# One edit in four places of a fused stencil and masked-pooling kernel: three small products ahead of the constants, the first running sums moved on GpSimd, and VectorE's branch moved behind the last output

## The chip, the cores and the metric

The kernel runs on one core of a Trainium2 chip. The metric is the device time of one execution in microseconds (us), the median of several runs; less is better. The engines are TensorE (PE in the profile, its weight loads PEld), VectorE (DVE), ScalarE (ACT), GpSimd (POOL) and SyncE (SP), each with an instruction stream of its own; they meet by semaphores.

## The reference

Two sequences (batch 2) of 2048 rows and 512 columns in float32 go through two steps; after each the result is added to `x`.

```python
# step 1: a stencil, with one zX, zY, zR per batch entry
lap_x = left - 2.0 * y + right        # within a row, reflected at the edges
lap_y = above - 2.0 * y + below       # between rows, reflected
du_dt = zX * lap_x + zY * lap_y + zR * y * (1.0 - y)
x = x + du_dt
# step 2: masked softmax pooling over the rows
scores = tanh(hidden @ W1 + b1) @ v                    # hidden is x
mask = l <= j, l >= j or l != j by the entry's type 0, 1 or 2
p = softmax(where(mask, scores, -1e30)) over l
x = x + (p @ hidden) / count(mask)
```

Where both types are 0 and the sum of |v| is at most 20, running sums without a maximum do (the short way); the kernel decides that on the device, by a flag, and has a general way too. In the profiled execution the short way ran.

## The kernel before

Rows are cut into 33 tiles of 128 rows, of which neighbours share two; one pair p of tiles (17 pairs, the last a single tile) is one step of the stencil. For each pair:

- SyncE loads it into `xin` (four slots). For the pairs in `ASIDE` (3, 5 and all later ones) it also loads the rows above and below, shifted, into `ab` (`load_near`).
- GpSimd sums the left and right neighbours into `lr` (`left_right`) and, for the pairs in `ASIDE`, those above and below into `sq` (`above_below`). Both together are `local(p)`.
- For the pairs 0, 1, 2 and 4 TensorE forms the vertical part and the diagonal with a tridiagonal matrix `tri` (`stencil_first`, `stencil`), and ScalarE squares x. For the pairs in `ASIDE` ScalarE forms the factor of x instead (`factor_of_x`).
- VectorE adds all up into `X1` (`evict_first`, `evict`): two operations of 128x1024 for a pair with `tri`, three for one in `ASIDE`.

The pooling goes by groups k of four tiles (8 groups, and the last tile by itself). TensorE turns the four tiles (`turn`) into `tps`, ScalarE keeps them as `x1T`, TensorE multiplies them with W1 (`w1_product(k)`), ScalarE takes the tanh (`tanh(k)`), TensorE the scores, ScalarE their exponentials e (`exp(k)`). GpSimd adds the exponentials up from group to group in `cs` (`sums(k)`, two operations on two columns). TensorE forms from these the running lengths (`lengths(k)`, which waits for e and for the first of the two sums), ScalarE multiplies them by the counts (`counted`), VectorE takes the reciprocals (`factors`). ScalarE scales the mask by e into `M` (`weights`); TensorE multiplies each tile with it (`pooled(j)`) into one of two banks of U, ScalarE copies the first row of the bank to the next tile (`carry`), and VectorE adds the scaled bank and `X1` into `outs` (`output(j)`), which SyncE stores. From the third tile on `pooled(j)` waits until output j-2 has left the same bank (`s_o`).

The order of the work is written out by hand for each engine. Around the change it is this.

*The start.* GpSimd sets `one` and `unit`, a row of 128 ones on one partition. TensorE waits for `one` and runs two products on constants only to be warm (`warm(512, 320)`), then takes the product of `unit` and `zrow` (the six z values on one partition), which spreads them over 128 partitions as `zall` in PSUM; then `warm(384)`, and then `stencil_first`, which waits for the first `tri`. VectorE waits for `zall`, copies it to `z`, forms the diagonal `cdia` of the matrix in two operations (-2 zX - 2 zY + zR; `constants`), and builds `tri` for batch entry 0 in two operations on 128x128 (`tridiagonal(0)`). After that come `nzR` (minus zR), `diagonals` (the same with 1 more, as ScalarE wants it) and `tridiagonal(1)`.

*GpSimd's queue.* Behind the first four pairs it takes `local(5)`, `sums(0)`, `local(6)`, then for every further k `local(2k+5)`, `sums(k)`, `local(2k+6)`.

*VectorE's end.* `decision` sets a flag by the types and the sum of |v|. VectorE loads the flag into a register (L1006) and branches (L1007): if the short way doesn't suffice it runs `ending`, `types` and `general`, a body of some 420 instructions, else `ending` alone. `ending` holds the outputs from number 24 on, the last factors and `output_last`. With the data at hand the short way suffices, and the branch is taken to the part behind that body. ScalarE makes the same branch behind its last store (L577, L578), over a body of some twenty instructions.

## Time and profile before

| what | us |
|---|---|
| median of 3 runs | 109.55 |
| lowest and highest of the runs | 109.37 and 111.6 |
| the profiled execution's own time | 110.53 |
| its span, from the first instruction to the last | 108.8 |
| TensorE busy in it | 100.7 (93%) |
| VectorE busy | 88.8 (82%) |
| ScalarE busy | 75.9 (70%) |
| GpSimd busy | 69.4 (64%) |

The profile shows one execution. Its span leaves out 1.7 us of the time measured for the same execution. Times in rows are microseconds from the span's start, unless marked ns. L12 is line 12 of the kernel. A row of the view in order of time has the start, the duration, the engine, the line, the operation, what is written from what, the size, and how many like instructions were put together (x4); in brackets stands how long the engine had been idle before it and what is taken to have released it. TensorE multiplies float32 in two passes, each with its own weight load and its own record.

### The profile page before, as it was taken

The page shows a single profiled execution, that of the slowest core. Times are in us where ns is not written, and L with a number is a line of the kernel's source. Part 1 is how long each engine was busy: PE and PEld are TensorE (multiplying, and loading weights), DVE is VectorE, ACT ScalarE, POOL GpSimd, SP SyncE. Part 2 cuts the span into 40 slices and gives each one's busy share as a digit, 9 for nine tenths or more (in the row PEclk, how much of TensorE's full clock was granted, in tenths as well). Part 3 has the DMA queues.
Part 4 walks back from the last instruction along what each step waited for, and adds up shares of the span by engine and source line. Part 5 has one row for each costly group of instructions (what it writes and reads, how often), then busy time and mean ns, then how long its engine had stood idle before and what let it go on. Part 6 is the DMA issues. An engine that isn't in the chain of part 4 may idle for free. (4 is left out here: it accounts for less than half of the span.)

```text
span 108.8 us, 1751 instructions
## 1 busy us (share of the span) xinstructions
PE 100.7 (93%) x416; PEld 59.5 (55%) x416; DVE 88.8 (82%) x129; ACT 75.9 (70%) x171; POOL 69.4 (64%) x87
## 2 busy tenths in 40 slices
PE   6999999998999998999899999998999899978950
PEld 3433658684575467546654675565556554644430
DVE  4669699878979999999999999999999678056680
ACT  1625757948789498859885987698679793557610
POOL 5799989989997995899499949993900100010000
PEclk9999999999999999999999999999999999999999
DMA  0989999999999999999999999841423254025574
GB/s 24 279 280 329 394 380 377 391 386 388 382 386 386 387 366 392 384 385 386 390 381 385 392 401 382 326 166 43 153 76 114 63 169 151 3 64 189 186 228 146
DMA packets 16928, 30.16 MB, mean 277 GB/s; under 512 B 1866, under 2 KB 2380, under 8 KB 16916
## 3 DMA queue, kind: packets, MB, share of 16 engines
q1 hardware_dynamic: 16860, 29.97, 76.9%
q14 instruction: 9, 0.07, 0.2%
q8 instruction: 3, 0.05, 0.2%
q10 hardware_dynamic: 56, 0.07, 0.2%
HBM read 21.64 MB, written 8.39 MB: 276 GB/s over the span
## 5 line engine op out<-in xcount | busy, mean ns | idle before, releaser
L1114 PE MATMUL U<-X,M 128*128 128x512 f32 x60 | 28.9, 601 | 1.2 <-ACT M L446 0.8
L1057 PE MATMUL hps<-x1T,W1s 128*128 128x512 f32 (+1 forms) x72 | 29.6, 554 | 0.3 <-ACT x1T L403 0.3
L630 POOL TENSOR_TENSOR sq<-ab 128x1024 f32<-128x1024 f32 (+1 forms) x13 | 29.6, 2279 | 0.4 <-DMA ab<-in_x 0.4
L623 POOL TENSOR_TENSOR lr<-xin 128x1020 f32<-128x1020 f32 (+1 forms) x16 | 29.3, 1833 | 0.0
L846 DVE SCALAR_TENSOR_TENSOR outs<-U,fac,X 128x512 f32<-128x512 f32 x30 | 21.4, 747 | 8.8 <-ACT X L467 6.4
L394 ACT ACTIVATE xps<-xin,cdia,nzR 128x1024 f32<-128x1024 f32 (+1 forms) x12 | 14.1, 1172 | 9.4 <-DVE X L787 9.4
L1046 PE MATMUL tps<-ident,X 128*128 128x128 f32 x132 | 17.6, 276 | 1.6 <-DVE X L787 1.5
L1046 PEld LDWEIGHTS tps<-ident,X 128*128 128x128 f32 x132 | 14.9, 142 | 7.3 <-issue 3.7
L1057 PEld LDWEIGHTS hps<-x1T,W1s 128*128 128x128 f32 x72 | 13.0, 190 | 10.8 <-issue 10.0
L467 ACT ACTIVATE X<-U 1x512 f32<-1x512 f32 x30 | 16.7, 578 | 3.1 <-PE U L1114 2.8
L675 POOL TENSOR_TENSOR cs<-cs,e 128x2 f32<-128x2 f32 x16 | 3.1, 192 | 24.7 <-ACT e L423 23.6
L403 ACT ACTIVATE x1T<-tps 128x512 f32<-128x512 f32 x33 | 17.7, 587 | 1.4 <-PE tps L1046 1.4
L787 DVE SCALAR_TENSOR_TENSOR X<-lr,z,xps 128x1024 f32<-128x1024 f32 (+1 forms) x14 | 17.4, 1243 | 0.5
L776 DVE SCALAR_TENSOR_TENSOR xps<-sq,z,xps 128x1024 f32<-128x1024 f32 (+1 forms) x12 | 14.9, 1245 | 0.4
L773 DVE TENSOR_TENSOR xps<-xps,xin 128x1024 f32<-128x1024 f32 (+1 forms) x12 | 14.2, 1184 | 1.1 <-ACT xps L394 0.6
L1114 PEld LDWEIGHTS U<-X,M 128*128 128x128 f32 x60 | 10.0, 189 | 8.8 <-issue 4.7
L1072 PEld LDWEIGHTS hps<-vb,hT 128*128 128x128 f32 x64 | 8.4, 192 | 3.8 <-issue 3.8
L446 ACT ACTIVATE M<-maskT,e 128x128 f32<-128x128 f32 x32 | 10.3, 388 | 0.0
L1072 PE MATMUL hps<-vb,hT 128*128 128x1 f32 x64 | 7.6, 240 | 0.0
L412 ACT ACTIVATE hT<-hps,vb 128x512 f32<-128x512 f32 x8 | 5.4, 672 | 2.5 <-PE hps L1057 2.5
L1126 PE MATMUL hps<-one 128*128 128x512 f32 (+2 forms) x6 | 4.8, 937 | 1.0 <-POOL one L637 1.0
L382 ACT ACTIVATE sq<-xin 128x1024 f32<-128x1024 f32 x3 | 3.2, 1052 | 2.2 <-DMA xin<-in_x 2.1
(121 smaller groups left out, 85.9 us busy)
## 6 DMA issues: line engine op xcount, KB each, us to landing
ab<-in_x SPq DMA_DIRECT2D x48, 256.0 KB, 5.1
out<-outs SPq DMA_DIRECT2D x32, 252.0 KB
xin<-in_x SPq DMA_DIRECT2D x30, 256.0 KB, 5.2
xin<-in_x SPq DMA_DIRECT2D x2, 252.0 KB
W1s<-in_L_cond_W SPq DMA_DIRECT2D x1, 256.0 KB, 5.7
xin<-in_x SPq DMA_DIRECT2D x2, 66.0 KB
ab<-in_x SPq DMA_DIRECT2D x2, 66.0 KB
ab<-in_x SPq DMA_DIRECT2D x2, 64.0 KB
```

Source lines behind the costliest of these rows:

```text
L403: nc.scalar.activation(x1T[:, k % 2, :, b * P:(b + 1) * P], tps[:, i % 2, :].rearrange("p (c t) -> p c t", c=DC), ACT.Copy).then_inc(s_xT, 1)
L467: nc.scalar.activation(X1[at:at + 1, to, :], bank(j)[0:1, :], ACT.Copy).then_inc(s_cz, 1)
L623: pool.tensor_tensor(to[:, :, 1:D - 1], src[:, :, 0:D - 2], src[:, :, 2:D], ALU.add).then_inc(s_lr, 1)
L630: pool.tensor_tensor(sq[:, p % 3, 0:w, :], near[:, m % NS, 0, 0:w, :], near[:, m % NS, 1, 0:w, :], ALU.add).then_inc(s_ud, 1)
L773: vec.tensor_tensor(to, to, xin[:, p % XS, 0:w, :], ALU.mult).then_inc(s_ux, 1)
L776: vec.scalar_tensor_tensor(out=to, in0=sq[:, p % 3, 0:w, :], scalar=z[:, 1, n:n + 1], in1=to, op0=ALU.mult, op1=ALU.add).then_inc(s_vert, 1)
L787: vec.scalar_tensor_tensor(out=X1[:, 2 * p:2 * p + w, :], in0=lr[:, p % 3, 0:w, :], scalar=z[:, 0, n:n + 1], in1=to, op0=ALU.mult, op1=ALU ...
L846: vec.scalar_tensor_tensor(out=outs[:, j % OS, :], in0=bank(j), scalar=fac[:, i:i + 1], in1=X1[:, i, :], op0=ALU.mult, op1=ALU.add).then_i ...
L1046: last = nc.tensor.transpose(tps[:, i % 2, c * P:(c + 1) * P], X1[:, i, c * P:(c + 1) * P], ident[:, :])
L1057: last = mm(hps[:, part], W1s[:, c, :], x1T[:, k % 2, c, part], start=(c == 0), stop=(c == DC - 1))
L1072: last = mm(hps[:, b:b + 1], hT[:, b * P:(b + 1) * P], vb[:, 0:1], start=True, stop=True)
L1114: mm(bank(j), M4[:, k % 2, i - GB * k, :], X1[:, i, :], start=True, stop=True).then_inc(s_U, 1)
```

## The change

There are four edits.

1. GpSimd sets a further row `minus` to -2.0 (it lies in a part of `M4` that is free then). TensorE, before `zall`, sums zR, -2 zX and -2 zY in three products on one row of weights each into `dia`, two columns of PSUM. VectorE builds `tri` with `dia` and `zall` as scalars straight from PSUM, without the copy `z` and the two sums ahead of it, and forms `nzR`, `cdia` and `z` between the two matrices (`constants`). `diagonals` is gone; the second matrix is built like the first.
2. TensorE waits for three memsets of GpSimd rather than two before the first of these products.
3. On GpSimd `sums(0)` goes between the two steps of pair 5.
4. On VectorE `ending` goes ahead of the flag's load and the branch.

```diff
--- before.py
+++ after.py
@@ -124,8 +124,10 @@
 
         unit = hTz[0:1, :]
         rows = M4[0:1, 1, 0:2, :]
+        minus = M4[0:1, 1, 2, :]
 
         zall, col = sps[:, 256:262], tps[:, 0, 0:2]
+        dia = sps[:, 268:270]
         total, tall = sps[:, 264:265], sps[:, 265:267]
 
         s_x = [[sem(f"s_x_slot{k}_{h}") for h in range(2)] for k in range(XS)]
@@ -636,6 +638,7 @@
 
             pool.memset(one[:, :], 1.0).then_inc(s_one, 1)
             pool.memset(unit, 1.0).then_inc(s_one, 1)
+            pool.memset(minus, -2.0).then_inc(s_one, 1)
             link(pool.memset(scl[:, 0:1], 1.0))
             link(pool.affine_select(out=scl[:, 0:1], in_=scl[:, 0:1], compare_op=ALU.is_ge, fill=0.0, base=R,
                                     pattern=[[0, 1]], channel_multiplier=-1))
@@ -679,9 +682,14 @@
             for p in range(1, 5):
                 local(p)
             for k in range(KG):
-                if 2 * k + 5 < PAIRS:
-                    local(2 * k + 5)
-                sums(k)
+                if k == 0:
+                    left_right(5)
+                    sums(0)
+                    above_below(5)
+                else:
+                    if 2 * k + 5 < PAIRS:
+                        local(2 * k + 5)
+                    sums(k)
                 if 2 * k + 6 < PAIRS:
                     local(2 * k + 6)
 
@@ -722,32 +730,18 @@
                 vec.memset(cnt[0:1, :], 1.0).then_inc(s_msk, 1)
 
 
-            def constants():
-                dve.wait_ge(s_zall, 1)
-                vec.tensor_copy(z[:, :, 0:2], zall.rearrange("p (q n) -> p q n", n=NB)).then_inc(s_z, 1)
-                dve.wait_ge(s_z, 1)
-                to = cdia[:, 0:2]
-                link(vec.scalar_tensor_tensor(out=to, in0=zall[:, 0:2], scalar=-2.0, in1=z[:, 2, 0:2], op0=ALU.mult, op1=ALU.add))
-                link(vec.scalar_tensor_tensor(out=to, in0=zall[:, 2:4], scalar=-2.0, in1=to, op0=ALU.mult, op1=ALU.add))
-                dve.wait_ge(s_con, 1)
-
-
-            def diagonals():
-                to = cdia[:, 0:2]
-                link(vec.tensor_scalar(to, zall[:, 4:6], 1.0, None, ALU.add))
-                link(vec.scalar_tensor_tensor(out=to, in0=zall[:, 0:2], scalar=-2.0, in1=to, op0=ALU.mult, op1=ALU.add))
-                link(vec.scalar_tensor_tensor(out=to, in0=zall[:, 2:4], scalar=-2.0, in1=to, op0=ALU.mult, op1=ALU.add))
-
-
             def tridiagonal(n):
                 by = U[:, 0, n * P:(n + 1) * P]
-                if n == 0:
-                    link(vec.scalar_tensor_tensor(out=by, in0=ident[:, :], scalar=cdia[:, n:n + 1], in1=ident[:, :],
-                                                  op0=ALU.mult, op1=ALU.add))
-                else:
-                    link(vec.tensor_scalar(by, ident[:, :], cdia[:, n:n + 1], None, ALU.mult))
-                vec.scalar_tensor_tensor(out=tri[:, n, :], in0=offd[:, :], scalar=z[:, 1, n:n + 1], in1=by,
+                link(vec.scalar_tensor_tensor(out=by, in0=ident[:, :], scalar=dia[:, n:n + 1], in1=ident[:, :],
+                                              op0=ALU.mult, op1=ALU.add))
+                vec.scalar_tensor_tensor(out=tri[:, n, :], in0=offd[:, :], scalar=zall[:, NB + n:NB + n + 1], in1=by,
                                          op0=ALU.mult, op1=ALU.add).then_inc(s_tri, 1)
+
+
+            def constants():
+                link(vec.tensor_scalar(nzR[:, 0:2], zall[:, 4:6], -1.0, None, ALU.mult))
+                link(vec.tensor_scalar(cdia[:, 0:2], dia, 1.0, None, ALU.add))
+                vec.tensor_copy(z[:, :, 0:2], zall.rearrange("p (q n) -> p q n", n=NB)).then_inc(s_z, 1)
 
 
             def evict_first():
@@ -869,11 +863,12 @@
                 output_last()
 
             settings()
+            dve.wait_ge(s_con, 1)
+            dve.wait_ge(s_zall, 1)
+            tridiagonal(0)
             constants()
-            tridiagonal(0)
-            link(vec.tensor_scalar(nzR[:, 0:2], zall[:, 4:6], -1.0, None, ALU.mult))
-            diagonals()
             tridiagonal(1)
+            dve.wait_ge(s_z, 1)
             evict_first()
             for p in range(1, 4):
                 evict(p)
@@ -1002,15 +997,15 @@
                     vec.nop().then_inc(s_nat[n], 1)
 
             decision()
+            ending()
             dve.wait_ge(s_fast, 1)
             short = dve.value_load(fasti[0:1, 0:1])
             with dve.If(short == 0):
-                ending()
                 types()
                 for n in range(NB):
                     general(n)
             with dve.Else():
-                ending()
+                dve.nop()
 
         @block.tensor
         def _(pe):
@@ -1127,8 +1122,11 @@
 
             pe.wait_ge(s_one, 1)
             warm(512, 320)
-            pe.wait_ge(s_one, 2)
+            pe.wait_ge(s_one, 3)
             pe.wait_ge(s_small, 48)
+            mm(dia, unit, zrow[:, 2, :], start=True, stop=False)
+            mm(dia, minus, zrow[:, 0, :], start=False, stop=False)
+            mm(dia, minus, zrow[:, 1, :], start=False, stop=True)
             mm(zall, unit, zrow[:, :, :], start=True, stop=True).then_inc(s_zall, 1)
             warm(384)
             stencil_first()
```

What this gives on TensorE, from its first instruction on. L1126 are the warming products, L1132 is `zall`, L1024 the first stencil. Before:

```order
L1126 MATMUL hps<-one 128x512
L1126 MATMUL hps<-one 128x320
L1132 MATMUL sps<-zrow,hTz 128x6
L1126 MATMUL hps<-one 128x384
L1024 MATMUL xps<-xin,tri 128x512 x2
```

And now (L1121 warming, L1130 `zall`, L1019 the stencil):

```order
L1121 MATMUL hps<-one 128x512
L1121 MATMUL hps<-one 128x320
L1127 MATMUL sps<-zrow,hTz 128x2
L1128 MATMUL sps<-zrow,M 128x2
L1129 MATMUL sps<-zrow,M 128x2
L1130 MATMUL sps<-zrow,hTz 128x6
L1121 MATMUL hps<-one 128x384
L1019 MATMUL xps<-xin,tri 128x512 x2
```

Three products of two columns (L1127 to L1129, `dia`) stand ahead of `zall`; the warming product of 384 columns still stands between `zall` and the stencil.

GpSimd, from left_right(5) on (L622 and L623 are left_right, L630 is above_below, L675 the two running sums). Before:

```order
L622 TENSOR_TENSOR lr<-xin 128x2x2
L623 TENSOR_TENSOR lr<-xin 128x2x510
L630 TENSOR_TENSOR sq<-ab 128x1024
L675 TENSOR_TENSOR cs<-cs,e 128x2 x2
L622 TENSOR_TENSOR lr<-xin 128x2x2
L623 TENSOR_TENSOR lr<-xin 128x2x510
L630 TENSOR_TENSOR sq<-ab 128x1024
```

And now (L624, L625, L632, L678 in the same roles):

```order
L624 TENSOR_TENSOR lr<-xin 128x2x2
L625 TENSOR_TENSOR lr<-xin 128x2x510
L678 TENSOR_TENSOR cs<-cs,e 128x2 x2
L632 TENSOR_TENSOR sq<-ab 128x1024
L624 TENSOR_TENSOR lr<-xin 128x2x2
L625 TENSOR_TENSOR lr<-xin 128x2x510
L632 TENSOR_TENSOR sq<-ab 128x1024
```

The two running sums stand ahead of above_below(5), and everything behind them is in its old order.

VectorE, from the flag to the end of `ending` (L846 are outputs, L825 and L828 the last group's factors, L832, L834 and L855 the last tile). Before:

```order
L797 TENSOR_SCALAR fasti<-sps,f 128x1
L1006 TENSOR_LOAD fasti
L1007 COMPARE_AND_BRANCH
L846 SCALAR_TENSOR_TENSOR outs<-U,fac,X 128x512 x4
L825 TENSOR_TENSOR sps<-sps,cnt 128x4
L828 RECIPROCAL fac<-sps 128x4
L846 SCALAR_TENSOR_TENSOR outs<-U,fac,X 128x512 x2
L846 SCALAR_TENSOR_TENSOR outs<-xps,fac,X 128x512 x2
L832 TENSOR_TENSOR sps<-sps,cnt 128x1
L834 RECIPROCAL fac<-sps 128x1
L855 SCALAR_TENSOR_TENSOR outs<-tps,fac,X 128x256 x2
```

And now (L840 outputs, L849 the last tile; the rows begin behind the flag's computation):

```order
L791 TENSOR_SCALAR fasti<-sps,f 128x1
L840 SCALAR_TENSOR_TENSOR outs<-U,fac,X 128x512 x4
L819 TENSOR_TENSOR sps<-sps,cnt 128x4
L822 RECIPROCAL fac<-sps 128x4
L840 SCALAR_TENSOR_TENSOR outs<-U,fac,X 128x512 x2
L840 SCALAR_TENSOR_TENSOR outs<-xps,fac,X 128x512 x2
L826 TENSOR_TENSOR sps<-sps,cnt 128x1
L828 RECIPROCAL fac<-sps 128x1
L849 SCALAR_TENSOR_TENSOR outs<-tps,fac,X 128x256 x2
L1002 TENSOR_LOAD fasti
L1003 COMPARE_AND_BRANCH
```

The load and the branch stand behind the last output; the body jumped over begins in the row after them, without `ending` in it.

## Rows read from the trace of the kernel before

**Rows 1.** The page's slices: busy tenths of VectorE, and TensorE's clock, in 40 slices.

```profile
DVE  4669699878979999999999999999999678056680
...
PEclk9999999999999999999999999999999999999999
```

**Rows 2.** In order of time, the first 12 us, TensorE and VectorE.

```profile
4.04 0.59 PE L1132 MATMUL sps<-zrow,hTz 1*128 1x6 f32 x2
...
4.56 1.65 PE L1126 MATMUL hps<-one 128*128 128x384 f32 x2
4.66 0.16 DVE L727 COPY z<-sps 128x6 f32<-128x6 f32 x1 [0.56 <-PE sps L1132]
...
5.25 0.36 DVE L745 SCALAR_TENSOR_TENSOR U<-ident,cdia 128x128 f32<-128x128 f32 x1
...
6.05 3.78 PE L1024 MATMUL xps<-xin,tri 128*128 128x512 f32 x4
...
9.76 0.29 PEld L1136 LDWEIGHTS tps<-one,M 1*128 1x128 f32 x2 [1.50 <-issue]
...
9.97 0.30 PEld L1137 LDWEIGHTS tps<-one,M 1*128 1x128 f32 x2
...
10.29 1.98 PE L1033 MATMUL U<-xin,tri 128*128 128x512 f32 x4
```

**Rows 3.** In order of time, VectorE alone, 8 to 45 us.

```profile
12.31 1.29 DVE L783 SCALAR_TENSOR_TENSOR U<-sq,nzR,U 128x1024 f32<-128x1024 f32 x1 [0.91 <-PE U L1033]
...
22.38 1.29 DVE L783 SCALAR_TENSOR_TENSOR xps<-sq,nzR,xps 128x1024 f32<-128x1024 f32 x1 [1.08 <-PE xps L1033]
...
27.66 1.29 DVE L776 SCALAR_TENSOR_TENSOR xps<-sq,z,xps 128x1024 f32<-128x1024 f32 x1
```

**Rows 4.** In order of time, 20 to 36 us, GpSimd and ScalarE.

```profile
20.96 2.36 POOL L630 TENSOR_TENSOR sq<-ab 128x1024 f32<-128x1024 f32 x1
...
23.16 0.35 ACT L423 ACTIVATE e<-hps,bia,scl 128x4 f32<-128x4 f32 x1 [1.38 <-PE hps L1072]
...
23.59 0.53 POOL L675 TENSOR_TENSOR cs<-cs,e 128x2 f32<-128x2 f32 x2 [0.28 <-ACT e L423]
...
33.16 0.53 POOL L675 TENSOR_TENSOR cs<-cs,e 128x2 f32<-128x2 f32 x2 [0.41 <-ACT e L423]
```

**Rows 5.** In order of time, 33 to 66 us, one round.

```profile
34.36 0.28 PE L1094 MATMUL sps<-e,triC 128*128 128x4 f32 x2
...
42.17 1.21 ACT L394 ACTIVATE xps<-xin,cdia,nzR 128x1024 f32<-128x1024 f32 x1 [0.40 <-DVE X L787]
...
43.51 1.22 DVE L773 TENSOR_TENSOR xps<-xps,xin 128x1024 f32<-128x1024 f32 x1
...
54.16 1.22 DVE L773 TENSOR_TENSOR xps<-xps,xin 128x1024 f32<-128x1024 f32 x1
```

**Rows 6.** VectorE's flag load and branch by line, then 92 to 97 us in order.

```profile
L1006 DVEq TENSOR_LOAD <-fasti x1: 544/544/544, 92.1 to 92.1; - x1
...
L1007 DVEq COMPARE_BRANCH  x1: 72/72/72, 92.7 to 92.7; - x1
...
92.96 0.59 ACT L467 ACTIVATE X<-U 1x512 f32<-1x512 f32 x1 [0.20 <-PE U L1114]
...
95.71 1.41 DVE L846 SCALAR_TENSOR_TENSOR outs<-U,fac,X 128x512 f32<-128x512 f32 x2 [3.64 <-ACT X L467]
...
96.60 1.96 PE L1114 MATMUL U<-X,M 128*128 128x512 f32 x4 [0.77 <-ACT M L446]
```

**Rows 7.** The end: last output, SyncE's wait, ScalarE's branch and its drain.

```profile
105.03 0.87 DVE L855 SCALAR_TENSOR_TENSOR outs<-tps,fac,X 128x256 f32<-128x256 f32 x2
...
SPq L355 <- DMA out<-outs: 1.9, 1, 1.9
...
L578 ACTq COMPARE_BRANCH  x1: 54/54/54, 107.0 to 107.0; - x1
...
L41 ACTq DRAIN  x1: 78/78/78, 107.4 to 107.4; - x1
```

## The prediction

> **What bounds the kernel now.** I read the page's slices first [rows 1], then VectorE in order of time for its waits [rows 3], then the three places that the diff touches [rows 2, 4 to 7].
>
> The slices show three stretches. From about the 13th slice (33 us) to the 31st VectorE is at 9 in nearly every slice, and in order of time it has no gap there: one round of two evictions and four outputs takes 10.65 us, the distance of the two L773 rows of [rows 5]. VectorE sets the pace. Before that stretch VectorE waits, mostly for TensorE: 0.91 us for the second pair's product and 1.08 us for the fifth's [rows 3]. TensorE in its turn goes through one queue without rest from the first product on, so what comes late at 6 us is late for good: nothing up to the busy stretch has room to take it up, and VectorE has no spare time inside it. Behind 88 us TensorE, ScalarE and VectorE hand each other banks, and VectorE has its longest pause, 3.64 us ahead of the first output behind the branch [rows 6].
>
> So the sum has three terms: how much later VectorE enters its busy stretch, whether it is made to wait inside it, and what the last outputs and the end of the program do. I work in the profiled execution's time (span 108.8, measured 110.53) and put the difference on the median, 109.55; the profiled execution lies 1.0 above the median, within the spread of the runs shown.
>
> **The start.** TensorE gets three products on one row of weights ahead of `zall`. Nothing covers them: `zall` starts at 4.03, directly behind the warming products, and VectorE sits waiting for it until 4.66 [rows 2]. Price of one: `zall` itself holds TensorE for 0.52 us (its first pass at 4.04, the next product's at 4.56), which is the upper bound, three times 0.52 or 1.56. The lower bound is the like pair on one row, L1136 and L1137, whose weights are 0.21 apart: three times 0.21 or 0.63. Those run at TensorE's 2.4 GHz level, though, and `zall` at the 1.2 GHz one: four passes of 512 columns take 3.78 us from 6.05 on and 1.98 us from 10.29 on, half of it, so the clock rose between the two, while TensorE streamed without a pause. (The page's clock line shows full speed in every slice; the lengths tell otherwise for the first 9.7 us.) At the lower level 0.21 becomes 0.43, and I take 3 x 0.43 = 1.3.
>
> In return VectorE needs less between `zall` and the first matrix. Before, 4.66 to 6.05: a copy and two sums of 0.2 each, then 0.8 for the two operations on 128x128. Now only the 0.8. VectorE starts at 4.66 + 1.3 = 5.96 and the matrix is usable at 6.76. That does not decide, though: the 384-column warming product stands between `zall` and the stencil on TensorE. It starts at 4.56 and fills the engine until just before 6.05, so now it starts at 5.86 and ends at 7.3. The 0.6 us saved on VectorE hides behind it; only the loading of the first weights, some 0.15, is saved. The stencil is 1.1 us late. The two halves run at the lower level up to about 9.7; if the clock rises at the same moment as before, what is then still to do (1.1 us at the lower level) takes half, and from L1136 on TensorE is 0.6 late. VectorE's first two evictions, 0.9 late, are not what the next one waits for: L783 at 12.31 waits for TensorE and comes 0.6 late, and so does the next at 22.38. First term **+0.6**; from +0.2 (the lower bound of the products, the clock as before) to +1.1 (their upper bound, or no help from the clock).
>
> The extra memset of 128 elements on GpSimd costs its queue about 0.15 us; it is covered by GpSimd's idle time ahead of the first sum from `ab` (above_below(3)), so nothing.
>
> **The sums.** Before, GpSimd finishes above_below(5), begun at 20.96, at 23.3, waits 0.28 for the exponentials and does sums(0) at 23.59 [rows 4]. They were bound by ScalarE's e (23.16 and 0.35, so 23.5), not by the queue, so moving them forward gains nothing. Now GpSimd finishes left_right(5) at 21.0, waits for e, which comes 0.6 later than before (24.2), and only then starts above_below(5), at 24.7 instead of 20.96. Queued behind it: the local sums of pairs 6 and 7, then sums(1). VectorE needs the fifth pair's vertical sum at 27.66 + 0.6 and gets it at 27.0: covered, with 1.2 us to spare. From the end of sums(0) to the wait ahead of sums(1) GpSimd worked from 24.1 to 32.75 (33.16 less its wait of 0.41), 8.6 us; now from 27.0 to 35.6. Sums(1) is at 35.6 instead of 33.16. lengths(1) on TensorE, at 34.36 [rows 5], would come at 34.97 and waits for it until 35.9: 0.95 us of stall on an engine that is full. The product with W1 behind it (eight passes of 0.43, 3.4 us) is then late by more than the time for which ScalarE let it lie before: its tanh waits some 0.3 for it, and the carries behind TensorE's pooled products take another piece, so factor_of_x(8), 42.17 before with 0.40 of slack, ends about 0.3 behind the time when VectorE wants it (43.51 before, no gap). Behind that GpSimd and TensorE are level again: sums(2) waited 1.42 us for e. Second term **+0.3**, from 0 (slack on ScalarE takes it) to +0.95 (all of TensorE's stall passes through).
>
> **The tail.** Before, VectorE loads the flag at 92.1 (544 ns), branches (72 ns), and the next instruction to do work starts at 95.71 [rows 6]. The view puts the 3.64 us down to ScalarE's row copy, but output(24) needs only the first copy, which was done at 93.6: the pause is the load and the jump, 2.9 of it behind the branch. It costs because TensorE's pooled(26) waits until output(24) is out of its bank: TensorE is free at 95.83 and starts at 96.60, 0.77 later. (The view names the masks of ScalarE; those of this group were long there.) With the branch gone from there output(24) runs at 93.6, pooled(26) starts at 95.8, and what follows hangs on TensorE, ScalarE's copy and VectorE in turn: -0.8, through to the last output.
>
> But the flag's load and the jump are not gone: they now stand behind the last output, over the same long body. VectorE's last output ended at 105.90 [rows 7]. Now 105.9 - 0.8 = 105.1, and 0.04 + 0.54 + 0.1 + 2.9 = 3.6 later VectorE reaches the end, at 108.7. The stores' end, which closed the program before (SyncE waits 1.9 us for the landing, then the span's end at 108.8), would be at 108.0. VectorE becomes the last; with some 0.2 for its drain and the closing barrier the end is at 108.9. Tail **+0.1**: from -0.8 (a jump hidden behind the stores) to +0.6 (the fetch slowed by the last stores).
>
> ScalarE has the same branch behind its last DMA: its branch at 107.0 (54 ns) is followed by its drain at 107.4. That jump, over a body of some twenty instructions, took 0.4 us, not 2.9; VectorE jumps over 420. The Trainium skill ("Runtime: NRT & Kernel Launch", Instruction fetch mechanics) says that a taken branch to a target outside the pages being held must fetch the page first, while a near one need not. By that rule VectorE pays at the end too, as its body is as long as before; the trace agrees, with 2.9 us against 0.4 us.
>
> **Sum.** 0.6 + 0.3 + 0.1 = +1.0 us: 109.55 + 1.0 = **110.55**, rounded 110.6, 0.9% more. About 2% is what a measurement of this kernel can tell from no change, so this is "no change", on its slower side. Its own range is 109.9 to 111.6.
>
> **The rivals.**
> A, slower: the clock. Before, TensorE rose to 2.4 GHz about when the first stencil ended, after streaming from 6.05 on; and three small products now stand ahead of that. If it stays at 1.2 GHz through stencil(1), four passes take 3.78 rather than 1.98, 1.8 us more, and the waits at 12.31 and 22.38 grow by it: 110.55 + 1.8 = 112.3, +2.5%. It decides from the point where the rise comes behind 10.9. For it: the runs of before themselves spread by 2 us, and the work of this stretch is moved against the clock. Against it: TensorE now goes from the warming product to the stencil without a gap. Of the pages, the Trainium skill ("TensorE: Matmul & The Clock Gate", What's actually happening) says that the moment of the rise varies from run to run; this one trace can't show that.
> B, the jump at the end is cheap (as ScalarE's 0.4, or already fetched while VectorE waits for the last products). Then the stores close the program: tail -0.8, and 110.55 - 0.9 = 109.6. For it: VectorE stands idle before it. Against it: it stood idle before, too, and still paid 2.9.
> C, faster: B, the sums' stall swallowed by ScalarE's slack and the start at its lower bound: +0.2 + 0 - 0.8, 108.9. Under 107.4, 2% below, would need a gain that no row shows.
>
> **How the numbers follow.** Forecast 0.65, A 0.15, B 0.13, C 0.07. Slower by over 2% (from 111.75): most of A and the top of the forecast's own range, 0.16. Faster by over 2%: 0.02. Within: 0.82. The range goes from 109.1, which leaves out C, to 112.2, which leaves out half of A.
>
> **What would show it.** Right: `zall`'s copy at about 6.0 and the first stencil at 7.3; L777 (before L783) 0.6 late; GpSimd idle over 3 us ahead of sums(0), sums(1) at 35 to 36 with TensorE's L1089 behind it; a short gap of VectorE near 44; no gap of 3.6 near 93; the end of the program some 3.5 us behind VectorE's last output. Wrong: the first stencil at 6.8 or earlier; TensorE at the lower level beyond 10.9; a drain of VectorE within 1 us of its branch; a gap on VectorE in the busy stretch of over 1 us.

## The result and the profile after

| | before | after |
|---|---|---|
| median of 17 runs each | 110.08 | 110.39 |
| lowest and highest | 109.19 and 112.52 | 108.56 and 113.47 |
| the profiled execution's own time | 110.53 | 108.87 |
| its span | 108.8 | 107.1 |
| VectorE busy | 88.8 (82%) | 88.6 (83%) |

The executions of either kernel fall into two groups. Of the kernel before 8 of 17 lie at 109.2 to 109.8, of the kernel after 6 of 17 at 108.6 to 109.2, and the rest of either kernel lies at 110 and more.

The ratio after/before is 0.991, with a 95% interval of 0.986 to 0.995; it compares the executions of each kernel that lie within 1.5% of its fastest, which are the six of the lower group for the kernel after, but all eight of the lower group and four of the upper one for the kernel before. By it the change makes the kernel 0.9% faster, about 1.0 us, while the prediction had it 0.9% slower. Some 0.3 of the 1.0 us comes from this unequal choice: lower group against lower group, the means are 109.55 and 108.83, so 0.7 us less. The upper groups are too spread to tell (medians 111.03 and 110.84). The medians over all executions stand the other way round (110.39 against 110.08), since they fall where the upper group begins, and the lower group is smaller in the kernel after; the means over all are 110.40 before and 110.25 after. So what is clear of the noise is a gain of 0.7 us in the lower group.

The page's slices of the kernel after, VectorE and the clock, to lay beside [rows 1]:

```profile
DVE  4499999598789998999999999999999678236860
...
PEclk9999999999999999999999999999999999999999
```

The busy stretch is the same, from the 13th slice to the 31st. Ahead of it the slices 3 to 7 are now at 9, where before two of 6 stood among them: the evictions come closer together. Behind it the 35th slice shows 2 where it was empty. The eighth slice has fallen from 8 to 5. The clock line is the same in both, and shows nothing of what follows.

In order of time, the first 12 us of the kernel after (L1127 to L1129 are the three new products, L1130 `zall`, L1121 the warming product, L1019 the first stencil; against [rows 2]):

```profile
4.03 0.58 PE L1127 MATMUL sps<-zrow,hTz 1*128 1x2 f32 x2
...
4.48 0.42 PE L1128 MATMUL sps<-zrow,M 1*128 1x2 f32 x2
...
4.76 0.36 PE L1129 MATMUL sps<-zrow,M 1*128 1x2 f32 x2
...
4.99 0.36 PE L1130 MATMUL sps<-zrow,hTz 1*128 1x6 f32 x2
...
5.28 0.92 PE L1121 MATMUL hps<-one 128*128 128x384 f32 x2
...
5.47 0.36 DVE L735 SCALAR_TENSOR_TENSOR U<-ident,sps 128x128 f32<-128x128 f32 x1 [1.37 <-PE sps L1130]
...
6.28 1.98 PE L1019 MATMUL xps<-xin,tri 128*128 128x512 f32 x4
```

The products start at 4.03, 4.48, 4.76, 4.99, the warming product at 5.28: distances of 0.45, 0.28, 0.23. TensorE's clock rose from 1.2 to 2.4 GHz in the middle of them, at about 4.6 us, after the warming products from 0.96 on; the 384 columns and the four passes of the stencil (1.98 us) run at the upper level. In the trace of before the stencil's four passes took 3.78 us and the rise came at about 9.7. The two traces are of different kinds of execution, and this outweighs the whole edit of the start. The two kinds of trace go with the two groups of times: every trace with the rise near 5 us below has a time of 108.6 to 109.6, every other one 109.9 or more.

VectorE in order of time (L777 is the fifth pair, L770 its next three-operation pair, L840 the first output; against [rows 3]):

```profile
20.81 1.29 DVE L777 SCALAR_TENSOR_TENSOR xps<-sq,nzR,xps 128x1024 f32<-128x1024 f32 x1 [1.08 <-PE xps L1028]
...
26.10 1.29 DVE L770 SCALAR_TENSOR_TENSOR xps<-sq,z,xps 128x1024 f32<-128x1024 f32 x1
...
29.84 1.41 DVE L840 SCALAR_TENSOR_TENSOR outs<-U,fac,X 128x512 f32<-128x512 f32 x2 [1.05 <-PE U L1109]
```

The fifth pair comes at 20.81 instead of 22.38, 1.57 us earlier. Ahead of the first output VectorE waits 1.05 us.

GpSimd, ScalarE and TensorE, 20 to 36 us (L425 is e, L678 the sums, L632 above_below, L1089 the lengths; against [rows 4]):

```profile
21.59 0.35 ACT L425 ACTIVATE e<-hps,bia,scl 128x4 f32<-128x4 f32 x1 [1.38 <-PE hps L1067]
...
22.02 0.53 POOL L678 TENSOR_TENSOR cs<-cs,e 128x2 f32<-128x2 f32 x2 [1.06 <-ACT e L425]
...
22.32 0.35 PE L1089 MATMUL sps<-e,triC 128*128 128x4 f32 x2
...
22.50 2.36 POOL L632 TENSOR_TENSOR sq<-ab 128x1024 f32<-128x1024 f32 x1
...
33.45 0.53 POOL L678 TENSOR_TENSOR cs<-cs,e 128x2 f32<-128x2 f32 x2
...
33.74 0.35 PE L1089 MATMUL sps<-e,triC 128*128 128x4 f32 x2 [0.79 <-issue]
```

and in the view of 33 to 66 us the row that answers to 43.51 of [rows 5]:

```profile
42.20 1.23 DVE L767 TENSOR_TENSOR xps<-xps,xin 128x1024 f32<-128x1024 f32 x1 [0.18 <-ACT xps L396]
```

GpSimd waits 1.06 us for e, at 22.02 does the sums, and begins above_below(5) at 22.50. The lengths of group 0 follow at 22.3. The sums of group 1 come at 33.45 without a wait for e, the lengths of group 1 wait 0.79 us, and VectorE has a gap of 0.18 us at 42.20.

The tail, against [rows 6, 7]. The branch by line (when it was issued), then 86 to 108 us in order of time:

```profile
L1003 DVEq COMPARE_BRANCH  x1: 72/72/72, 103.4 to 103.4; - x1
...
91.67 0.59 ACT L469 ACTIVATE X<-U 1x512 f32<-1x512 f32 x1 [0.20 <-PE U L1109]
92.39 0.75 DVE L840 SCALAR_TENSOR_TENSOR outs<-U,fac,X 128x512 f32<-128x512 f32 x1 [1.61 <-ACT X L469]
...
94.41 1.96 PE L1109 MATMUL U<-X,M 128*128 128x512 f32 x4
...
102.84 0.88 DVE L849 SCALAR_TENSOR_TENSOR outs<-tps,fac,X 128x256 f32<-128x256 f32 x2
```

SyncE's wait for the landing of the last stores (us in total, times, longest), and the last instruction of VectorE and of SyncE by line:

```profile
SPq L357 <- DMA out<-outs: 2.4, 1, 2.4
```

```profile
L41 DVEq DRAIN  x1: 57/57/57, 106.8 to 106.8; - x1
L41 SPq DRAIN  x1: 7/7/7, 106.9 to 106.9; - x1
```

The pause of 3.64 us is gone. Output(24) runs at 92.39, behind the row copy of ScalarE, and pooled(26) at 94.41 without an idle time. The branch is issued at 103.4, while the last output still runs (102.84 and 0.88, so to 103.72). VectorE's drain comes at 106.8, 3.4 us behind the branch, and SyncE's at 106.9: jump and stores end together.

### The profile page after: what moved, and what is told of

Its sections match the earlier page's. It is cut to its first block and busy times, and to the rows that moved or that the text cites. A ratio compares the mean times of both kernels' runs of the same rounds, so it can differ in the third digit from the quotient of the medians.

```text
span 107.1 us, 1760 instructions
## 1 busy us (share of the span) xinstructions
PE 98.8 (92%) x422; PEld 59.3 (55%) x422; DVE 88.6 (83%) x125; ACT 76.2 (71%) x171; POOL 69.6 (65%) x88
## 5 line engine op out<-in xcount | busy, mean ns | idle before, releaser
L632 POOL TENSOR_TENSOR sq<-ab 128x1024 f32<-128x1024 f32 (+1 forms) x13 | 29.6, 2278 | 0.0
L625 POOL TENSOR_TENSOR lr<-xin 128x1020 f32<-128x1020 f32 (+1 forms) x16 | 29.3, 1832 | 0.0
L840 DVE SCALAR_TENSOR_TENSOR outs<-U,fac,X 128x512 f32<-128x512 f32 x30 | 21.4, 747 | 8.1 <-ACT X L469 4.8
L678 POOL TENSOR_TENSOR cs<-cs,e 128x2 f32<-128x2 f32 x16 | 3.1, 193 | 23.5 <-ACT e L425 22.4
L770 DVE SCALAR_TENSOR_TENSOR xps<-sq,z,xps 128x1024 f32<-128x1024 f32 (+1 forms) x12 | 14.9, 1245 | 0.4
L1089 PEld LDWEIGHTS sps<-e,triC 128*128 128x128 f32 x16 | 2.8, 189 | 4.0 <-issue 4.0
```

Source lines behind the costliest of these rows:

```text
L625: pool.tensor_tensor(to[:, :, 1:D - 1], src[:, :, 0:D - 2], src[:, :, 2:D], ALU.add).then_inc(s_lr, 1)
L632: pool.tensor_tensor(sq[:, p % 3, 0:w, :], near[:, m % NS, 0, 0:w, :], near[:, m % NS, 1, 0:w, :], ALU.add).then_inc(s_ud, 1)
L770: vec.scalar_tensor_tensor(out=to, in0=sq[:, p % 3, 0:w, :], scalar=z[:, 1, n:n + 1], in1=to, op0=ALU.mult, op1=ALU.add).then_inc(s_vert, 1)
L840: vec.scalar_tensor_tensor(out=outs[:, j % OS, :], in0=bank(j), scalar=fac[:, i:i + 1], in1=X1[:, i, :], op0=ALU.mult, op1=ALU.add).then_i ...
```

## The experiments

Twelve runs follow: nine kernels made from the kernel before or after by edits in the three places, and three repeats (the kernel before twice, `sums_only` once). "Early" and "late" below is the moment at which TensorE's clock rose in a trace, read from the four passes of the first stencil: 1.9 to 2.0 us when it was up before them, 3.8 us when it rose behind them, between these when it rose during them. "Lower group" is the executions under 110 us (`before_no_body`, which is faster in both kinds, has its own figures). The kernel before was timed beside each batch of runs again, and a group's mean is set against that of the same batch. The ratios mix the groups unequally here too, so each says less than the comparison within a group.

### Each edit alone, and the change without its sums

The tail alone (`tail_only`):

```diff
             decision()
+            ending()
             dve.wait_ge(s_fast, 1)
...
             with dve.If(short == 0):
-                ending()
                 types()
...
             with dve.Else():
-                ending()
+                dve.nop()
```

> The kernel before with one edit: the outputs from number 24 on stand ahead of the flag's load and the branch. Theory 1 (the tail carries the whole gain: TensorE's wait for output(24) goes, 0.85 us, and the jump at the end runs beside the landing of the stores): 0.8 to 0.9 us less than before, ratio about 0.992; in the trace VectorE's drain within 0.1 us of SyncE's. Theory 2 (the prediction's: the jump becomes the last thing of the program): no gain, ratio 0.999 to 1.002, SyncE done over 0.5 us before VectorE's drain.

Measured: ratio 0.995 (0.990 to 0.999). In the lower group the mean is 109.34 (six of 12 executions) against 109.71 (15 of 35), so 0.4 us less. That is half of what theory 1 had; its drain of VectorE level with SyncE's came out. The trace is an early one, and it has the start and GpSimd's order of the kernel before. So it also shows what that order does there. In order of time, TensorE's first stencil, then 20 to 36 us, GpSimd, ScalarE, TensorE and VectorE's first output:

```profile
6.05 1.98 PE L1024 MATMUL xps<-xin,tri 128*128 128x512 f32 x4 [0.40 <-DVE tri L749]
...
20.72 2.36 POOL L630 TENSOR_TENSOR sq<-ab 128x1024 f32<-128x1024 f32 x1
...
21.36 0.36 ACT L423 ACTIVATE e<-hps,bia,scl 128x4 f32<-128x4 f32 x1 [1.38 <-PE hps L1072]
...
23.04 0.53 POOL L675 TENSOR_TENSOR cs<-cs,e 128x2 f32<-128x2 f32 x2
...
23.33 0.35 PE L1094 MATMUL sps<-e,triC 128*128 128x4 f32 x2 [1.07 <-issue]
...
29.93 1.61 DVE L846 SCALAR_TENSOR_TENSOR outs<-U,fac,X 128x512 f32<-128x512 f32 x2 [1.37 <-ACT X L467]
```

With the early rise e is there at 21.72 (21.36 and 0.36), but GpSimd is in above_below(5) from 20.72 to 23.08. The sums start without a wait for e, at 23.04, and TensorE stands idle for 1.07 us ahead of the lengths of group 0 (named "issue", since it waits for a semaphore that the view doesn't follow). VectorE's wait ahead of the first output is 1.37 us. The first stencil, at 6.05, waits 0.40 us for `tri` here: with the early rise it is VectorE that holds it up, not the warming product.

The end of the same kernel, SyncE's wait and then the two drains by line:

```profile
SPq L355 <- DMA out<-outs: 2.9, 1, 2.9
```

```profile
L41 DVEq DRAIN  x1: 57/57/57, 107.5 to 107.5; - x1
L41 SPq DRAIN  x1: 7/7/7, 107.6 to 107.6; - x1
```

The landing of the last store took 3.3 us from its issue at 103.99 (its wait of 2.9 starts 0.4 later); VectorE's drain at 107.5 is again level with SyncE's.

The sums alone (`sums_only`):

```diff
             for k in range(KG):
-                if 2 * k + 5 < PAIRS:
-                    local(2 * k + 5)
-                sums(k)
+                if k == 0:
+                    left_right(5)
+                    sums(0)
+                    above_below(5)
+                else:
+                    if 2 * k + 5 < PAIRS:
+                        local(2 * k + 5)
+                    sums(k)
```

> The kernel before with one edit: sums(0) between the two steps of pair 5. Theory 1 and the prediction: 0.3 us more, ratio about 1.003, GpSimd without a wait ahead of sums(1), which comes 2 us late, and a stall of TensorE ahead of the lengths of group 1. Rival (the early sums help group 0, or ScalarE's slack takes the delay): no change or less, ratio 0.997 to 1.000.

Measured: ratio 0.993 (0.988 to 0.998). Its profiled execution took 110.84 and is a late one. In order of time, 20 to 46 us:

```profile
23.61 0.53 POOL L675 TENSOR_TENSOR cs<-cs,e 128x2 f32<-128x2 f32 x2 [2.71 <-ACT e L423]
...
35.04 0.52 POOL L675 TENSOR_TENSOR cs<-cs,e 128x2 f32<-128x2 f32 x2
...
35.33 0.36 PE L1099 MATMUL sps<-e,triC 128*128 128x4 f32 x2 [0.79 <-issue]
...
43.79 1.23 DVE L778 TENSOR_TENSOR xps<-xps,xin 128x1024 f32<-128x1024 f32 x1 [0.18 <-ACT xps L394]
```

Up to VectorE's row at 38.14 this trace agrees with that of before within 0.02 us. Then the sums of group 1 stand at 35.04 instead of 33.16, the lengths wait for them, and VectorE starts at 43.79 instead of 43.51 [rows 5]: 0.28 us lost, for good. That is what the prediction said. And still the ratio says 0.7% faster: the five executions of this kernel that it holds are all of the lower group, those of the kernel before 15 of the lower group and nine of the upper. Lower group against lower group it is 109.23 against 109.71, 0.5 us less.

The start alone (`start_only`), the kernel after with the tail and the sums put back:

```diff
             decision()
-            ending()
...
-                if k == 0:
-                    left_right(5)
-                    sums(0)
-                    above_below(5)
```

> The kernel after without its edits of the sums and of the tail, so the three products, the new constants and the new order of VectorE's start alone. Theory 1 (the clock's rise falls where it falls, whatever this edit does; at the 2.4 GHz level the products cost 0.7 and VectorE saves 0.6): 0.1 to 0.3 us more in runs of the same clock, ratio about 1.002. Theory 3 (the products themselves bring TensorE's clock up earlier, 4.6 us in the trace after against 9.7 before): 1 us or more less, ratio 0.985 to 0.991. The prediction (the products at 1.2 GHz): 0.6 us more, ratio 1.005.

Measured: ratio 1.006 (1.002 to 1.011), the median of 12 runs 111.04. Its trace is a late one; TensorE in order of time:

```profile
4.49 0.56 PE L1123 MATMUL sps<-zrow,M 1*128 1x2 f32 x2
4.91 0.56 PE L1124 MATMUL sps<-zrow,M 1*128 1x2 f32 x2
...
7.28 3.46 PE L1014 MATMUL xps<-xin,tri 128*128 128x512 f32 x4
```

The products are 0.43 apart, and the stencil starts at 7.28 instead of 6.05 (1.2 us; the prediction had 1.1). Theory 3 falls: the products don't bring the clock up. Of twelve executions only one lies below 110 us, against 15 of 35 of the kernel before; the ratio holds this one and six of the upper group, so in good part it shows how often each kind came, not what the edit costs in one kind.

The change without its sums (`after_old_sums`):

```diff
-                if k == 0:
-                    left_right(5)
-                    sums(0)
-                    above_below(5)
-                else:
-                    if 2 * k + 5 < PAIRS:
-                        local(2 * k + 5)
-                    sums(k)
+                if 2 * k + 5 < PAIRS:
+                    local(2 * k + 5)
+                sums(k)
```

> The kernel after with sums(0) back behind above_below(5), so start and tail alone. Theory 1: 0.3 us less than the kernel after, so 0.9 to 1.2 us under the kernel before, ratio 0.989 to 0.992 or lower, and no gap of VectorE of half a microsecond between 29 and 45 us. Rival (the sums cost nothing): equal to the kernel after.

Measured: ratio 1.006 (1.002 to 1.010). This went against both theories of that moment, which had the sums cost 0.3 us or nothing. Set against the 0.991 of the kernel after this would make 1.5% for putting them back. But the ratio here holds one execution of the lower group and eight of the upper, that of the kernel after the lower group alone, so most of the 1.5% is the share of the groups. The one execution of the lower group, 109.52, is 0.2 us under its batch's 109.71, where the kernel after is 0.7 under its own. That agrees with the 0.5 us of the next section, but rests on one execution.

### When the sums' move pays

Theory 4, formed on these four: the sign of the sums' edit hangs on the moment of the clock's rise. Four runs bear on it.

`before_again`, the kernel before unchanged:

> The kernel before, unchanged, for a trace in which TensorE's clock rises early (4 to 6 us; the first trace has 9.7). Theory 4 (the sign of the sums' edit hangs on that moment): with an early rise e(0) comes 1.5 to 2 us earlier, at about 21.7, GpSimd is still in above_below(5) until 23, sums(0) starts without a wait for e, TensorE stands 1 us ahead of the lengths of group 0, and the execution is at 109.2 to 109.7. Rival (the moment shifts everything alike): sums(0) still waits for e, as in the first trace. Ratio 1.00 either way.

It gave a late trace again (first stencil 3.74 us, profiled execution 110.47; all four executions lie above 110). So it says nothing on the question.

`sums_tail`, sums and tail with the old start:

```diff
-            mm(dia, unit, zrow[:, 2, :], start=True, stop=False)
-            mm(dia, minus, zrow[:, 0, :], start=False, stop=False)
-            mm(dia, minus, zrow[:, 1, :], start=False, stop=True)
             mm(zall, unit, zrow[:, :, :], start=True, stop=True).then_inc(s_zall, 1)
```

(and VectorE's `constants`, `diagonals` and `tridiagonal` as before)

> The kernel after with the old start: sums and tail alone. Theory 4: in executions with an early rise 0.5 less by the sums and 0.4 less by the tail, so 0.9 us under the kernel before, ratio 0.990 to 0.993, and 0.2 under the kernel after, which pays for its start. Rival (the start is what makes the kernel after faster): ratio 0.996 or more.

Measured: ratio 0.989 (0.985 to 0.993), median of 12 runs 108.96. In the lower group the mean is 108.77 (nine of 12) against 109.67 (14 of 29), 0.9 us less, which is what theory 4 had. Its trace is early, and the kernel differs from `tail_only` by the sums' edit alone; the fifth pair starts at 20.58 and e at 21.36 in both. In order of time, the fifth pair, then 20 to 36 us, and VectorE's row that answers to 43.51 of [rows 5]:

```profile
20.58 1.29 DVE L788 SCALAR_TENSOR_TENSOR xps<-sq,nzR,xps 128x1024 f32<-128x1024 f32 x1 [0.51 <-PE xps L1038]
...
21.80 0.53 POOL L675 TENSOR_TENSOR cs<-cs,e 128x2 f32<-128x2 f32 x2 [0.43 <-ACT e L423]
...
22.10 0.35 PE L1099 MATMUL sps<-e,triC 128*128 128x4 f32 x2
...
29.19 1.61 DVE L851 SCALAR_TENSOR_TENSOR outs<-U,fac,X 128x512 f32<-128x512 f32 x2 [0.62 <-ACT X L467]
...
33.23 0.52 POOL L675 TENSOR_TENSOR cs<-cs,e 128x2 f32<-128x2 f32 x2
...
33.51 0.36 PE L1099 MATMUL sps<-e,triC 128*128 128x4 f32 x2 [0.79 <-issue]
...
41.97 1.23 DVE L778 TENSOR_TENSOR xps<-xps,xin 128x1024 f32<-128x1024 f32 x1 [0.18 <-ACT xps L394]
```

The lengths of group 0 are at 22.10 instead of 23.33, the first output at 29.19 instead of 29.93 (0.74 earlier), and at 41.97 a gap of 0.18 us gives back a part. The same row in `tail_only` is at 42.46, so 0.49 us are gained, and the last output is 0.48 earlier. The loss at the lengths of group 1 is there in both kinds of execution; the gain at group 0 is there in the early ones alone.

`before_third` and `sums_again`, one further execution each of the kernel before and of the sums alone:

> The kernel before, unchanged, one look for a trace with an early rise of TensorE's clock (first stencil of 2.0 us instead of 3.8). Theory 4: e(0) at about 21.7, GpSimd in above_below(5) until 23.1, sums(0) without a wait, TensorE standing about 1 us ahead of the lengths of group 0, the execution at 109.3 to 109.9. With a late rise: the first trace again, 110.4 to 110.9.

> The kernel before with the sums' edit alone, one look for a trace with an early rise. Theory 4: sums(0) at 21.8, the lengths of group 0 at 22.1, then 0.3 lost at the lengths of group 1, 0.5 us less in all than the kernel before with an early rise, so 108.9 to 109.4. With a late rise: 110.8 to 111.1 as in its first trace.

The first was late once more: 110.62, e at 23.75, GpSimd waiting for it 0.67 us. The second was early: 109.02, the sums at 21.80. In order of time, the lengths of group 0 and VectorE's row that answers to 43.51 of [rows 5]:

```profile
22.10 0.35 PE L1099 MATMUL sps<-e,triC 128*128 128x4 f32 x2
...
41.98 1.23 DVE L778 TENSOR_TENSOR xps<-xps,xin 128x1024 f32<-128x1024 f32 x1 [0.19 <-ACT xps L394]
```

So the same kernel loses 0.28 us against the kernel before in a late execution (43.79 and 43.51) and gains 0.48 in an early one (41.98 and 42.46). The mate of the early one is `tail_only`, which is the kernel before up to the branch at 92 us. In both pairs VectorE's fifth pair and e start within 0.02 us of each other.

### The jump

`after_no_body`, without the general way of VectorE, so that the branch is to a near place:

```diff
                 types()
-                for n in range(NB):
-                    general(n)
```

> The kernel after without the call of general for VectorE, which leaves out the general way (not run with these data), so that the branch behind the last output jumps over a few instructions. Theory 5 (the fetch behind the jump holds up the end and the landing of the last stores): VectorE's drain within 1 us of its branch, the last store landed 2.3 us after its issue instead of 2.8 to 3.3, 0.4 to 0.6 us less than the kernel after, ratio to before 0.985 to 0.987. Rival (the landing varies by itself, and the jump is hidden): the same time as the kernel after, ratio 0.990 to 0.992.

SyncE's wait, then the drains by line:

```profile
SPq L357 <- DMA out<-outs: 2.1, 1, 2.1
```

```profile
L41 DVEq DRAIN  x1: 93/93/93, 105.8 to 105.8; - x1
...
L41 SPq DRAIN  x1: 7/7/7, 108.6 to 108.6; - x1
```

VectorE's drain is 0.3 us behind its branch (105.5) instead of 3.4. The last store, issued at 105.84, had landed 2.5 us later. From the start of the last output to the span's end it is 3.9 us instead of 4.3 in the kernel after. The trace is a late one (110.58), and of twelve executions one was low, at 108.26. The upper group's median is 110.36, against 110.84 of the kernel after in another batch. So the gain of 0.4 to 0.6 us that was expected rests on one trace and on a comparison across batches.

`before_no_body`, the same edit in the kernel before:

> The kernel before without the call of general for VectorE (the general way is left out), so a near jump in the old place. Theory 5: the pause ahead of output(24) shrinks from 3.6 to some 1.5 us (the copy it then waits for), pooled(26) starts 0.8 us earlier, the landing of the stores as before: 0.8 to 0.9 us less, ratio 0.992. Rival (the pause is not the jump's distance but the flag's load and ScalarE's copy): no change.

Measured: ratio 0.993 (0.988 to 0.997). The executions of this kernel lie at 108.5 to 109.0 (five), 109.6 to 109.9 (six) and 111.25; the trace, with 109.88, is a late one, and starts its last output 0.8 us earlier than the trace of before. In order of time, output(24) and pooled(26):

```profile
93.77 0.75 DVE L846 SCALAR_TENSOR_TENSOR outs<-U,fac,X 128x512 f32<-128x512 f32 x1 [1.61 <-ACT X L467]
...
95.79 1.96 PE L1112 MATMUL U<-X,M 128*128 128x512 f32 x4
```

The pause is down from 3.64 to 1.61 us, though the flag's load (546 ns) is still in it. So what made it long was the jump over the long body.

Over all traces, the time from the issue of the last store to its landing is 2.2 to 2.5 us in the eight without a far jump at the end (before, `before_again`, `before_third`, `sums_only`, `sums_again`, `start_only`, and the two without the body), and 2.8 to 3.3 us in the first four with one (after, `tail_only`, `after_old_sums`, `sums_tail`). The two kernels of the next section, which have one too, came to 3.2. So with the far jump at the end the stores land about half a microsecond later, though VectorE itself is never clearly the last: in all six its drain comes 0.1 to 0.2 us ahead of SyncE's. How the jump holds the stores up, or they it, no trace shows.

### The start once more

`zall_early` is `sums_tail` with `zall` between the warming products:

```diff
-            warm(512, 320)
+            warm(512)
...
-            warm(384)
+            warm(320, 384)
```

> Sums and tail as in the kernel after, the start as before, but zall goes between the first warming product (512 columns) and the other two (320, 384). VectorE is busy with its settings until 4.1 us in every trace, so zall is there when it comes: its copy starts at 4.1 instead of 4.66, the first stencil at 5.5 to 5.6 instead of 6.05. Theory 6 (TensorE's order of small and large products costs nothing where VectorE is still busy): 0.5 us less than the kernel with sums and tail alone in executions with the same clock, at best 107.9, ratio to before 0.984 to 0.988. Rival (GpSimd's sums of the first pairs, or a later rise of the clock, take it back): the same as that kernel, ratio 0.989.

Measured: ratio 0.988 (0.984 to 0.992), median 108.87; all of twelve executions between 108.33 and 109.52. TensorE, first 14 us:

```profile
2.97 0.59 PE L1137 MATMUL sps<-zrow,hTz 1*128 1x6 f32 x2
3.49 2.57 PE L1131 MATMUL hps<-one 128*128 128x320 f32 x4
5.90 1.88 PE L1029 MATMUL xps<-xin,tri 128*128 128x512 f32 x4
```

`zall` is taken at 2.97. The stencil comes at 5.90, not 5.5: the two warming products behind `zall` fill TensorE until then. The fifth pair is 0.26 us earlier than in `sums_tail`, half of what was expected. Between the two kernels the ratios don't decide. It is the best of this study by median and by spread, since none of its twelve executions is in the upper group. Within the lower group it isn't: its mean is 0.7 us under the kernel before of its batch (108.86 against 109.52), that of `sums_tail` 0.9.

`products_early` does the same with the kernel after (`warm(512)`, the four small products, `warm(320)`):

> The kernel after with its three products and zall between the first warming product and the second (512, then the four small ones, then 320; no 384). The products cost 1.3 us at TensorE's lower level and end at about 4.3; VectorE, ready at 4.1, starts at 4.4 and the first stencil runs at 5.2 to 5.3 instead of 7.3 or 6.3. Theory 6: 1 us or more less than the kernel after in executions with the same clock. Theory 7 (the start of the kernel after costs twice, by its length and because fewer executions see an early rise of the clock): of twelve runs at most three in the lower cluster. Rival: a share like before, 5 or 6 of 12.

Measured: ratio 1.004 (1.000 to 1.009), so no gain. The products start at 2.97 and are 0.43 apart, the stencil starts at 6.00 instead of 5.2 to 5.3, behind the warming product of 320 columns, and takes 3.11 us: the clock rose in its second half. One run in twelve, at 109.18, is in the lower group, and it isn't below those of the kernel after. So theory 6 fails here, and the count that theory 7 named holds.

## Why the prediction failed, step by step

**What bounds the kernel.** VectorE's busy stretch, what feeds it and the tail were read rightly; every later start was carried through to the end in full, as the pairs of traces show.

**The execution that was read.** This is the root. The profiled execution of before took 110.53 and the median shown was 109.55. The prediction noted that it lay 1.0 above "within the spread", worked out every term in it, and put the difference on the other kind of execution. Two of the three runs shown lay in the lower group, the kind that no row of the trace described. The text itself said that the clock rose at about 9.7, and it made a rival only of a later rise, never of an earlier one.

**The start, +0.6.** For a late rise the term holds: 0.43 a product, the stencil 1.2 late, and, at a rise at nearly the same moment (`after_no_body`), the fifth pair at 22.89 instead of 22.38, +0.5. In the other two late traces with all three products in their place it is at 22.73 (`after_old_sums`) and 23.29 (`start_only`), where the first stencil took 2.90 and 3.46 us: by an estimate from these lengths the rise came 0.3 us earlier and 0.8 us later than in `after_no_body`, and that moves the term between +0.35 and +0.9. With an early rise the three products take 0.45, 0.28 and 0.23, and the stencil is at 6.28 instead of 6.05: +0.23. There the old start has the stencil wait for VectorE (0.40 us in `tail_only`), so the time saved on VectorE counts, which the prediction had hide behind the warming product.

**The sums, +0.3.** This is the step that failed: "they were bound by ScalarE's e, not by the queue, so moving them forward gains nothing". It holds in late executions, where the cost of +0.28 was found as forecast. In early ones e is there 1.8 us sooner while GpSimd is where it was (above_below(5) at 20.72 in `tail_only`, 20.96 before); the queue is then the bound by 1.3 us, and the move gains 0.49 net. The margin in [rows 4] was a wait of 0.28 us between two engines of which only one shifts with the moment of the rise.

**The tail, +0.1.** The gain of 0.8 up to the last output was right (0.9: 15.9 us from VectorE's start on the last tile to its start on the last output before, 15.0 after). The price at the end was taken in series and isn't: the flag's load runs beside the last outputs (branch at 103.4, last output to 103.72), so VectorE is level with the stores, not 0.7 behind them. Against that the stores themselves land half a microsecond later. From VectorE's start on the last tile to the span's end it is 19.7 us before (89.1 to 108.8) and 19.3 after (87.8 to 107.1): -0.4 instead of +0.1. The gain was right; that the load starts only behind the last output, and that the stores land as before, was wrong.

**The sum.** For early executions the terms as measured are +0.23 - 0.49 - 0.4 = -0.7 us, and the lower groups differ by 0.7; the 1.0 of the ratio holds the unequal choice besides. The parts agree with their own groups too: -0.4 for the tail, -0.5 for the sums, -0.9 for both. For late ones the traces give +0.5 + 0.3 - 0.4 = +0.4, and +1.0 was forecast. No times bear this +0.4 out: the upper groups' medians differ by 0.2 the other way, within their spread. So of the 1.7 us between the forecast and the lower group the step of the sums makes 0.8, the tail 0.5 and the start 0.4.

**The rivals.** C had the sign and nearly the size (108.9, 0.65 less), at a chance of 0.07, and the stated range left it out. That is luck in the main: it had the start at +0.2, which the early executions bear out (+0.23), but the sums at 0 instead of -0.49 and the tail at -0.8 instead of -0.4. B (a cheap jump) had the right end of the program for a wrong reason: the jump took 3.4 us. A (a later rise) was not seen in a trace; the latest is in `start_only`, within the stencil.

**What stays open.** The kernels with the three products show fewer executions of the lower group. In the experiments it is one of 12 in each of four such kernels, 4 of 48, against 37 of 87 of the kernel before in the same batches, which is more than chance gives; in the batch of the result, though, it is 6 of 17 against 8 of 17. The two kernels with sums, tail and no such products have 9 of 12 and 12 of 12. So how often the early rise comes seems to hang on the start, but how, and why the kernel after came so much oftener into the lower group than its own variants, is open. Nor was an early trace of the unchanged kernel before caught in three; `tail_only` stands for it up to the branch.

## What to carry to other kernels

Before a trace is used as a clock for every term, ask which kind of execution it is: a profiled time 1 us off the median may be one moment of TensorE's clock, and then each step that rests on two engines arriving together has to be worked out at both moments. A step moved ahead in a queue pays when the queue is what it waited for, and which of the two is last may change with nothing in the program. A branch moved behind the last work is not free: its load overlaps, but with its jump beside the stores these landed half a microsecond later here. And where times fall into groups, compare group with group before a ratio is believed.

## What the runs showed of the hardware

- The rise of TensorE's clock from 1.2 to 2.4 GHz came, in the same program up to that point, at about 5 us or at about 10 us (first stencil 1.98 or 3.78 us; in one kernel at 8.5), and VectorE's fifth pair is then at 20.58 or at 22.38 (`sums_again` and `sums_only`: 20.58 and 22.39). The Trainium skill ("TensorE: Matmul & The Clock Gate", What's actually happening) says that the moment varies from run to run by half a microsecond either way; the traces here show some 5 us between the two, and the measurement decides. The clock line of the profile's page stood at full speed in every slice up to the last one in all of them.
- A taken branch of VectorE over some 420 instructions held it for 2.9 us in mid-program (before) and 3.1 to 3.8 us beside the last stores, over a short body for 0.3 us (`after_no_body`) and at most 0.9 (`before_no_body`, branch at 92.8, next output at 93.77). The Trainium skill ("Runtime: NRT & Kernel Launch", Instruction fetch mechanics) says that a target outside the pages being held has to be fetched first; the traces agree.
- With that jump beside the last stores their landing took 2.8 to 3.3 us (six traces) instead of 2.2 to 2.5 (eight).
- A load of the flag into a register (544 ns, at 102.9) was issued and done while the last output (102.84 to 103.72) was still running.
